# Wide attention: value products of two key tiles back to back in every second step, instead of one in each step

## The chip, the cores and the metric

One NeuronCore of a Trainium2 chip runs the whole program. The metric is the device time of one execution in microseconds (us).

## The reference, cut to what matters

The program is four layers of a decoder, each a cross-attention and a feed-forward part with residuals, over x of 8 batches, 512 tokens and 256 features in f32. The change lies in the cross-attention of the third layer, with 16 heads of 64 features each:

```
Q = split_heads(input_Q @ W_Q)
K = split_heads(input_K @ W_K)
V = split_heads(input_V @ W_V)
scores = jnp.einsum('bhsd,bhtd->bhst', Q, K) / np.sqrt(D_K)
attn = jax.nn.softmax(scores, axis=-1)
value = jnp.einsum('bhst,bhtd->bhsd', attn, V)
value = value.transpose(0, 2, 1, 3).reshape(b, s, HEADS * D_K)
return value @ W_O
```

## The kernel before

The stage is `wide_attention_stage`. Its unit of work is a pair of heads of one batch, n = (b, g): two heads of 64 features fill the 128 rows of a tile. There are 8 pairs in a batch and 8 batches, 64 pairs. Batch 0 and batch 7 are written out, batches 1 to 6 are a loop (`batches`, lines 299 to 303).

All engines run their own program and meet on semaphores; the order on each engine is written out by hand. For one pair, TensorE does four steps s = 0 to 3, one for each tile of 128 keys (`pair`, lines 460 to 495):

- `scores_T(n, s)` (L397): scores with keys on the partitions, for both heads, into the only buffer `ps_t`. VectorE's `shift` (L608) takes it from there, adding the spread-out negative maximum, into `exps[s]`, and ScalarE's `exp` (L537) follows in place.
- `scores(n + 2, s)` (L376): the plain scores of the pair two further on, of which VectorE's `take_max` (L588) only needs the maximum.
- `attend(.., i)` (L410): the value product, the values of key tile i times `exps[i]`, added up over the four key tiles in the one buffer `ps_o`. It waits for `exp_done` of that tile; for i = 0 also for the values and for `inverted` of the pair before, since VectorE's reciprocal reads `ps_o`.
- Beside them stand the works of other pairs. In step 0: `turn_max` (L382), half of `output` of the pair two before (L434), `sums` of the pair before (L419), and half of the max spread of the next pair (L387). In step 1: the other half of the spread and of the output, and the q projection of the pair three further on (L355). In step 2 the k projection (L355), in step 3 the values of the next pair (L364). All of these projections, turns and spreads use the one buffer `ps_m` in turn; each waits (`mixed`, line 439) until ScalarE or VectorE has taken the one ahead of it.

`sums(last)` puts the softmax denominators into `ps_o`. It waits until ScalarE has copied the raw heads out of there (`copy_raw`, L543, which itself waits for the fourth value product through `valued`), and until GpSimd has added up the exponentials (`add_keys`, L324). VectorE's `invert` (L616) then takes the reciprocal; in VectorE's queue it stands between `split_max` (L594 to L598) of step 0 and `shift(n, 1)`. ScalarE's order in step 1 is: take the first spread, `exp(n, 1)`, take the second spread (L532), and in step 2 it begins with the q projection (L518).

The value product of a key tile comes one step behind its scores: `attend(n, s - 1)` in steps 1 to 3, and key tile 3 of the pair before in step 0. `shift(n, i)` waits on `valued` until the product of the pair before has read `exps[i]`.

A matrix product in f32 is two matmul instructions. The scores use half of the array's rows for each head (form 64*128), the value products and the sums half of its columns (form 128*64), the projections and outputs the whole.

Of the kernel before, what the change touches and what calls it, by code (L numbers as in the profile page):

```python
# [16 lines left out]
QT = S // P  # L17
# [210 lines left out]
def wide_attention_stage(nc, C, w):  # L228
# [12 lines left out]
    with ExitStack() as ctx:  # L241
# [32 lines left out]
        def no(n):  # L274
            return n[0] * G + n[1]

        def is_first(n):
            return isinstance(n[0], int) and n == (0, 0)
# [4 lines left out]
        def on(n, d):  # L283

            b, g = n
            b, g = b + (g + d) // G, (g + d) % G
            if isinstance(b, int) and not 0 <= b < B:
                return None
            return b, g
# [15 lines left out]
        with nc.Block() as block:  # L305
# [41 lines left out]
            def _(pe):  # L347
# [3 lines left out]
                def project(n, m):  # L351
                    b, g = n
                    of = C.nT if m == "q" else C.ctxT
                    for i in range(DK):
                        ins = nc.tensor.matmul(ps_m[:], W[m][:, i, g * P:(g + 1) * P], of[:, i, batch_cols(b)],  # L355
                                               start=(i == 0), stop=(i == DK - 1))
                    ins.then_inc(filled, 1)

                def values(n):
                    b, g = n  # L360
                    pe.wait_ge(kv_staged, b + 1)
                    for t in range(QT):
                        for i in range(DK):
                            ins = nc.tensor.matmul(ps_m[:, t * P:(t + 1) * P], kv_chunk[:, i, t * P:(t + 1) * P],  # L364
                                                   W["v"][:, i, g * P:(g + 1) * P], start=(i == 0), stop=(i == DK - 1))
                    ins.then_inc(filled, 1)

                def scores(n, t):
                    m, u = no(n), n[1] % 4
                    if t == 0:  # L370
                        pe.wait_ge(qk_ready, 2 * m + 2)
                    if t or not is_first(n):
                        pe.wait_ge(maxed, m * QT + t)
                    for h in range(HG):
                        own = slice(h * HD, (h + 1) * HD)
                        ins = nc.tensor.matmul(ps_s[:, h * S:(h + 1) * S], q[u][own, t * P:(t + 1) * P], k[u][own, :],  # L376
                                               start=True, stop=True)
                    ins.then_inc(scored, 1)

                def turn_max(n):  # L380
                    pe.wait_ge(maxed, (no(n) + 1) * QT)
                    nc.tensor.transpose(ps_m[:, :P], neg_max[n[1] % 2][:], C.ident[:]).then_inc(filled, 1)  # L382

                def spread_max(n, h):
                    pe.wait_ge(max_split, no(n) + 1)
                    for t in range(QT):
                        ins = nc.tensor.matmul(ps_m[:, t * P:(t + 1) * P], chosen[:, t * HG + h, :], max_parts[:],  # L387
                                               start=True, stop=True)
                    ins.then_inc(filled, 1)

                def scores_T(n, i):
                    m, u = no(n), n[1] % 4
                    if i or not is_first(n):
                        pe.wait_ge(shifted, m * QT + i)
                    for h in range(HG):
                        own = slice(h * HD, (h + 1) * HD)
                        ins = nc.tensor.matmul(ps_t[:, h * S:(h + 1) * S], k[u][own, i * P:(i + 1) * P], q[u][own, :],  # L397
                                               start=True, stop=True)
                    ins.then_inc(scored_T, 1)

                def attend(n, i):
                    m = no(n)
                    pe.wait_ge(exp_done, m * QT + i + 1)
                    if i == 0:
                        pe.wait_ge(v_ready, m + 1)
                        if not is_first(n):
                            pe.wait_ge(inverted, m)
                    for h in range(HG):
                        own = slice(h * HD, (h + 1) * HD)
                        ins = nc.tensor.matmul(ps_o[own, :], v[n[1] % 2][:, i, own], exps[i][:, h, :], start=(i == 0),  # L410
                                               stop=(i == QT - 1))
                    ins.then_inc(valued, 1)

                def sums(n):
                    m = no(n)
                    pe.wait_ge(raw_copied, m + 1)
                    pe.wait_ge(totalled, (m + 1) * (QT - 1))
                    for h in range(HG):
                        ins = nc.tensor.matmul(ps_o[h * HD:(h + 1) * HD, :], C.ones[:, :HD], total[:, h, :], start=True,  # L419
                                               stop=True)  # L420
                    ins.then_inc(summed, 1)

                def output(n, half):
                    b, g = n
                    if half == 0:
                        pe.wait_ge(normalised, no(n) + 1)
                        if g == 0:
                            if not (isinstance(b, int) and b == 0):
                                pe.wait_ge(out_taken, b * 2)
                            for x in range(2):  # L430
                                nc.tensor.matmul(ps_a[:, x * 512:(x + 1) * 512], none16[:],
                                                 chosen[:, :QT, :].rearrange("r t c -> r (t c)"), start=True, stop=True)
                    for t in (2 * half, 2 * half + 1):
                        ins = nc.tensor.matmul(ps_a[:, t * D:(t + 1) * D], headsT[g % 2][:, t * P:(t + 1) * P], wo[:, g, :],  # L434
                                               start=False, stop=True, skip_group_check=True)
                    ins.then_inc(out_added, 1)

                def mixed(n, use):
                    pe.wait_ge(taken, uses(n, use))
# [20 lines left out]
                def pair(n):  # L460
                    last, before, following, far = on(n, -1), on(n, -2), on(n, 1), on(n, AHEAD)
                    for s in range(QT):
                        scores_T(n, s)
                        if on(n, 2) is not None:
                            scores(on(n, 2), s)
                        if s:
                            attend(n, s - 1)
                        elif last is not None:
                            attend(last, QT - 1)
                        if s == 0:  # L470
                            if following is not None:
                                mixed(n, "turn")
                                turn_max(following)
                            if before is not None:
                                output(before, 0)
                            if last is not None:
                                sums(last)
                            if following is not None:
                                mixed(n, "spread0")
                                spread_max(following, 0)  # L480
                        if s == 1:
                            if following is not None:
                                mixed(n, "spread1")
                                spread_max(following, 1)
                            if before is not None:
                                output(before, 1)
                            if far is not None:
                                mixed(n, "q")
                                project(far, "q")
                        if s == 2 and far is not None:  # L490
                            mixed(n, "k")
                            project(far, "k")
                        if s == 3 and following is not None:
                            mixed(n, "v")
                            values(following)

                def batch(b):
                    for g in range(G):
                        pair((b, g))

                batches(batch, pe)
                n = (B - 1, G - 1)
                attend(n, QT - 1)
                for half in range(2):
                    output(on(n, -1), half)
                sums(n)
# [2551 lines left out]
```

## Time and profile before

| | |
|---|---|
| three runs, median (lowest to highest) | 6612.28 us (6611.53 to 6627.45) |
| the profiled execution, own time | 6611.86 us |
| its span | 6609.9 us |
| mean granted TensorE clock, whole span | 0.875 |
| TensorE busy (matmul), whole span | 4940.7 us, 75% |
| VectorE busy | 3713.4 us, 56% |
| ScalarE busy | 2084.1 us, 32% |
| GpSimd busy | 1914.6 us, 29% |
| wide attention, first to last value product | 2904.5 to 4380.0 us |

The span is from the first to the last instruction on the core; the execution's own time has little around it. In the rows PE is TensorE (PEld its weight loads), DVE is VectorE, ACT is ScalarE, POOL is GpSimd. PEclk is the share of full clock that TensorE was granted: 1.00 is 2.4 GHz and 0.50 is 1.2 GHz. The ends of matmuls are modelled and overlap the next start, so starts are the better measure. "idle before" is the time that the engine had stood when the instruction began, and what released it.

### The profile page before, as it was taken

How to read it: one execution, taken by the hardware profiler on the slowest of the kernel's cores; microseconds unless marked ns; L12 is line 12 of the kernel's file. 1: busy time of each engine (PE TensorE's matmuls, PEld its weight loads, DVE VectorE, ACT ScalarE, POOL GpSimd, SP SyncE). 2: the span in 40 equal slices, each digit the busy share in tenths (PEclk: the TensorE clock that was granted, in tenths of full speed). 3: DMA queues.
4: the chain of work that ended last, by engine and by line, in shares of the span. 5: the costliest groups of instructions: out<-in, count | busy, mean ns of one | idle time of the engine just before them, and what ended most of it. 6: DMA issues, size and time to landing. Idle time of an engine off the chain costs nothing. (4 is left out here: it accounts for less than half of the span.)

```text
span 6609.9 us, 88384 instructions
## 1 busy us (share of the span) xinstructions
PE 4940.7 (75%) x26716; PEld 2500.1 (38%) x26716; DVE 3713.4 (56%) x7228; ACT 2084.1 (32%) x3735; POOL 1914.6 (29%) x1734
## 2 busy tenths in 40 slices
PE   5888888847839994669999999965699938886241
PEld 3555555425613332333333333333233314443131
DVE  3877878840137665645555555555566655554501
ACT  2222222112316553223333333320365613443010
POOL 1666666613221110013333333320111101110043
PEclk8999999968959997879999999987799969998566
DMA  4333333214522220000000000000222212221034
GB/s 126 87 88 86 84 86 89 78 36 161 177 55 68 65 64 18 0 26 1 0 0 0 0 0 0 0 5 0 62 67 63 48 42 56 64 61 25 1 112 103
DMA packets 267548, 348.00 MB, mean 53 GB/s; under 512 B 109048, under 2 KB 192122, under 8 KB 262204
## 3 DMA queue, kind: packets, MB, share of 16 engines
q1 hardware_dynamic: 226620, 250.92, 13.9%
q0 software_dynamic: 40704, 94.24, 5.0%
q8 instruction: 124, 2.03, 0.1%
q14 instruction: 100, 0.82, 0.0%
HBM read 252.99 MB, written 90.70 MB: 52 GB/s over the span
## 5 line engine op out<-in xcount | busy, mean ns | idle before, releaser
L2563 DVE TENSOR_REDUCE neg_max<-ps_scores 128x1 f32<-128x512 f32 (+3 forms) x1536 | 917.0, 621 | 578.2 <-PE ps_scores L2209 316.6
L2433 ACT ACTIVATE exps<-ps_scores_T 128x512 f32<-128x512 f32 (+3 forms) x1536 | 798.2, 543 | 869.5 <-PE ps_scores_T L2224 506.1
L1424 POOL DMA_INDIRECT gathered<-kv_table,row_index x768 | 791.0, 1030 | 499.7 <-DVE sampled L1837 231.9
L2209 PE MATMUL ps_scores<-k_stack,q_stack 96*128 96x512 bf16 (+4 forms) x1536 | 570.5, 373 | 116.3 <-DVE neg_max L2563 88.7
L608 DVE TENSOR_TENSOR exps<-ps_scores_T,max_spread 128x1024 f32<-128x1024 f32 x256 | 309.5, 1209 | 563.9 <-PE ps_scores_T L397 435.9
L1617 PE MATMUL ps_picked<-ctx_T,kv_parts 128*64 128x512 bf16 x5376 | 612.3, 383 | 8.8 <-DVE ctx_T L1814 5.6
L2224 PE MATMUL ps_scores_T<-q_stack,k_stack 98*128 98x512 bf16 (+4 forms) x1536 | 555.5, 363 | 53.3 <-DMA q_stack<-max_parts 25.6
L1814 DVE TENSOR_SCALAR ctx_T<-index_all,key_numbers 128x1024 bf16<-128x1024 f16 x896 | 383.1, 490 | 191.8 <-PE ps_picked L1617 142.7
L537 ACT ACTIVATE exps<-exps 128x1024 f32<-128x1024 f32 x256 | 270.6, 1057 | 586.2 <-DVE exps L608 586.2
L324 POOL TENSOR_TENSOR total<-total,exps 128x1024 f32<-128x1024 f32 x128 | 300.7, 2349 | 393.8 <-ACT exps L537 393.8
L1617 PEld LDWEIGHTS ps_picked<-ctx_T,kv_parts 128*64 128x64 bf16 x5376 | 293.8, 110 | 306.4 <-issue 41.2
L199 PE MATMUL turned<-ident,normed 128*128 128x128 f32 x576 | 119.0, 385 | 358.5 <-DVE normed L163 268.1
L2240 PE MATMUL ps_out<-exps,v 128*32 128x512 f32 (+3 forms) x3072 | 381.3, 569 | 1.7 <-ACT exps L2433 1.7
L410 PE MATMUL ps_out<-exps,v 128*64 128x512 f32 x1024 | 278.0, 620 | 95.1 <-DVE recip L616 93.7
L2224 PEld LDWEIGHTS ps_scores_T<-q_stack,k_stack 98*128 98x128 bf16 (+1 forms) x1536 | 149.7, 98 | 513.3 <-ACT exps L2433 348.4
L588 DVE TENSOR_REDUCE neg_max<-ps_scores 128x2 f32<-128x1024 f32 x256 | 310.6, 1213 | 33.7 <-PE ps_scores L376 33.7
L2143 POOL TENSOR_TENSOR rest<-q_full,q_parts 128x512 f32<-128x512 f32 x48 | 55.5, 1156 | 898.7 <-ACTq L2414 607.1
L397 PE MATMUL ps_scores_T<-q,k 64*128 64x512 f32 x1024 | 293.9, 642 | 0.3 <-DVE exps L608 0.3
L2209 PEld LDWEIGHTS ps_scores<-k_stack,q_stack 96*128 96x128 bf16 (+1 forms) x1536 | 152.4, 99 | 316.8 <-DVE neg_max L2563 209.9
L376 PE MATMUL ps_scores<-k,q 64*128 64x512 f32 x1024 | 268.9, 596 | 3.8 <-DVE neg_max L588 3.1
L616 DVE RECIPROCAL recip<-ps_out 128x512 f32<-128x512 f32 x64 | 214.9, 3357 | 84.1 <-PE ps_out L419 84.1
L199 PEld LDWEIGHTS turned<-ident,normed 128*128 128x128 f32 x576 | 102.7, 203 | 374.3 <-DVE normed L163 280.3
(443 smaller groups left out, 8185.2 us busy)
## 6 DMA issues: line engine op xcount, KB each, us to landing
index_all<-index_rows SPq DMA_DIRECT2D x224, 256.0 KB, 3.3
q_parts_dram<-q_parts SPq DMA_DIRECT2D x144, 128.0 KB
k_parts_dram<-k_parts SPq DMA_DIRECT2D x144, 128.0 KB
q_stack<-q_parts_dram SPq DMA_DIRECT2D x96, 192.0 KB
k_stack<-k_parts_dram SPq DMA_DIRECT2D x96, 192.0 KB
kv_table<-kv_rows SPq DMA_DIRECT2D x128, 128.0 KB
gathered<-kv_table,row_index POOLq DMA_INDIRECT x768, 2.6
q_stack<-q_parts_dram SPq DMA_DIRECT2D x96, 128.0 KB
```

The costliest lines, as they stand in the source:

```text
L324: nc.gpsimd.tensor_tensor(total[:], first[:], exps[i][:], ALU.add).then_inc(totalled, 1)
L397: ins = nc.tensor.matmul(ps_t[:, h * S:(h + 1) * S], k[u][own, i * P:(i + 1) * P], q[u][own, :], start=True, stop=True)
L588: nc.vector.tensor_reduce(neg_max[n[1] % 2][:, t * HG:(t + 1) * HG], ps_s[:].rearrange("p (h k) -> p h k", h=HG), AX_X, ALU.max, negate=Tr ...
L608: nc.vector.tensor_tensor(exps[i][:], ps_t[:].rearrange("p (h k) -> p h k", h=HG), max_spread[n[1] % 2][:], ALU.add).then_inc(shifted, 1)
L1424: nc.gpsimd.indirect_dma_start(got[x][:, t, n - pen[hp], h, :], None, table[u][hp // 2], bass.IndirectOffsetOnAxis(ap=row_idx[u][:, t, hp, ...
L1617: ins = nc.tensor.matmul(bank[h * CW:(h + 1) * CW, :], tab[:, c, 2 * hp + h, part, :], hot[:, n, c, h * S:(h + 1) * S], start=(c == 0 and ...
L1814: nc.vector.tensor_scalar(hot[:, n, c, :], idxb[n][:], of_chunk[:, c:c + 1], None, ALU.is_equal) \
L2209: ins = nc.tensor.matmul(ps_s[u % 2][:, :keys(t)], stack["q"][c][:MAX_ROW, hh, t * P:(t + 1) * P], stack["k"][c][:MAX_ROW, hh, :keys(t)], ...
L2224: ins = nc.tensor.matmul(ps_t[u % 2][:, q0:], stack["k"][c][:ROWS, hh, i * P:(i + 1) * P], stack["q"][c][:ROWS, hh, q0:], start=True, stop ...
L2240: ins = nc.tensor.matmul(ps_o[h * VW:(h + 1) * VW, q0:], v[c][:, i, (g % 2) * HQ + h, :], exps[i % 2][:, h, q0:], start=(i == 0), stop=(i ...
L2433: nc.scalar.activation(exps[i % 2][:, h, q0:], ps_t[u % 2][:, q0:], ACT.Exp).then_inc(exp_done, 1)
L2563: nc.vector.tensor_reduce(neg_max[ahead[1] % 2][:, u:u + 1], ps_s[u % 2][:, :keys(t)], AX_X, ALU.max, negate=True).then_inc(maxed, 1)
```

## The change

In `pair`, step 2 does the value products of this pair's key tiles 0 and 1, and step 0 those of the previous pair's key tiles 2 and 3. Steps 1 and 3 do none. At the end, the last pair's products 2 and 3 follow together. The arithmetic, the operands and the other engines' programs stay.

```diff
@@ -463,10 +463,12 @@
                         scores_T(n, s)
                         if on(n, 2) is not None:
                             scores(on(n, 2), s)
-                        if s:
-                            attend(n, s - 1)
-                        elif last is not None:
-                            attend(last, QT - 1)
+                        if s == 2:
+                            attend(n, 0)
+                            attend(n, 1)
+                        elif s == 0 and last is not None:
+                            attend(last, 2)
+                            attend(last, 3)
                         if s == 0:
                             if following is not None:
                                 mixed(n, "turn")
@@ -500,7 +502,8 @@
 
                 batches(batch, pe)
                 n = (B - 1, G - 1)
-                attend(n, QT - 1)
+                attend(n, 2)
+                attend(n, 3)
                 for half in range(2):
                     output(on(n, -1), half)
                 sums(n)
```

## Rows read from the trace of the kernel before

**Rows 1.** Busy us by stretch, in the stage: length, PE, PEld, DVE, ACT, POOL, then PEclk.

```profile
3600.00:3800.00 200.00, 183.91 (x793) 76.45 (x791) 113.22 (x97) 64.48 (x86) 71.09 (x35) 0.99 0.00 0
```

**Rows 2.** Order of time, one looped pair: start, us, engine, line, what, idle before.

```profile
3526.93 1.13 PE L397 MATMUL ps_scores_T<-q,k 64*128 64x512 f32 x4
3527.47 0.19 PEld L376 LDWEIGHTS ps_scores<-k,q 64*128 64x128 f32 x2 [0.23 <-issue]
...
3527.90 0.19 PEld L376 LDWEIGHTS ps_scores<-k,q 64*128 64x128 f32 x2 [0.24 <-issue]
...
3528.85 1.08 PE L410 MATMUL ps_out<-exps,v 128*64 128x512 f32 x4
...
3530.59 0.58 ACT L543 ACTIVATE heads_T<-ps_out 128x512 f32<-128x512 f32 x1
...
3531.31 1.08 PE L419 MATMUL ps_out<-total,ones 128*64 128x512 f32 x4 [0.25 <-ACT heads_T L543]
...
3532.43 3.36 DVE L616 RECIPROCAL recip<-ps_out 128x512 f32<-128x512 f32 x1 [1.15 <-PE ps_out L419]
...
3532.45 0.69 PE L397 MATMUL ps_scores_T<-q,k 64*128 64x512 f32 x1
...
3535.93 1.08 PE L410 MATMUL ps_out<-exps,v 128*64 128x512 f32 x4 [1.45 <-DVE recip L616]
...
3536.94 0.39 PE L387 MATMUL ps_mixed<-max_parts,chosen 40*128 40x128 bf16 x4
...
3537.27 1.13 PE L434 MATMUL ps_added<-w_o,heads_T 128*128 128x256 f32 x4
3537.86 0.58 ACT L532 ACTIVATE max_spread<-ps_mixed 128x512 f32<-128x512 f32 x1
...
3538.49 0.30 PEld L355 LDWEIGHTS ps_mixed<-normed_T,w_q 128*128 128x128 f32 x2 [0.50 <-ACT max_spread L532]
...
3540.41 1.13 PE L397 MATMUL ps_scores_T<-q,k 64*128 64x512 f32 x4
...
3547.17 1.08 PE L410 MATMUL ps_out<-exps,v 128*64 128x512 f32 x4
...
3548.18 2.05 PE L364 MATMUL ps_mixed<-w_v,kv_chunk 128*128 128x128 f32 x16
...
3550.16 1.13 PE L397 MATMUL ps_scores_T<-q,k 64*128 64x512 f32 x4
```

**Rows 3.** Order of time on PE, a pair of the first batch (written out, not looped).

```profile
2990.32 1.13 PE L397 MATMUL ps_scores_T<-q,k 64*128 64x512 f32 x4
...
2994.37 1.08 PE L419 MATMUL ps_out<-total,ones 128*64 128x512 f32 x4
```

**Rows 4.** Order of time, step 0 of the first pair of a looped batch.

```profile
3503.30 1.13 PE L397 MATMUL ps_scores_T<-q,k 64*128 64x512 f32 x4
...
3508.08 1.08 PE L419 MATMUL ps_out<-total,ones 128*64 128x512 f32 x4
```

**Rows 5.** Busy time by stretch: the first and the last of four low-clock stretches.

```profile
3466.30:3469.70 3.40, 3.40 (x7) 1.55 (x6) 0.26 (x1) 0.71 (x2) 2.34 (x1) 0.50 0.00 0
...
4029.50:4032.90 3.40, 3.40 (x7) 1.97 (x8) 0.55 (x1) 1.00 (x2) 2.34 (x1) 0.50 0.00 0
```

**Rows 6.** Order of time on PE, the pair with the first low-clock stretch.

```profile
3467.27 3.13 PE L355 MATMUL ps_mixed<-normed_T,w_q 128*128 x4
3470.33 1.13 PE L397 MATMUL ps_scores_T<-q,k 64*128 64x512 f32 x4
```

**Rows 7.** Busy time by stretch, two stops of PE in other stages.

```profile
2741.20:2743.90 2.70, 0.09 (x2) 0.05 (x2) 1.71 (x4) 2.06 (x4) 0.00 (x0) 0.78 0.00 0
2744.00:2746.00 2.00, 2.00 (x11) 1.40 (x10) 0.22 (x1) 0.00 (x0) 0.00 (x0) 0.50 0.00 0
...
676.20:679.60 3.40, 0.07 (x3) 0.05 (x1) 2.89 (x7) 0.91 (x3) 2.21 (x3) 1.00 0.08 19
679.60:683.00 3.40, 3.40 (x32) 2.92 (x34) 3.10 (x9) 2.23 (x5) 2.77 (x3) 1.00 0.44 93
```

## The prediction

> **What bounds the kernel now.** I read the page first: the share of busy time by engine, then the 40 slices. The change touches TensorE's order in one stage only, the wide attention between about 2900 and 4380 us, so the next view is the busy time by stretches inside that stage. There TensorE is busy for 183.91 of 200 us and VectorE for 113.22 [rows 1], at a granted clock of 0.99. That reads as a TensorE bound, and a reader might conclude that any saved TensorE work is saved time. The order of time in one pair of heads says otherwise, so I read that third [rows 2].
>
> One pair takes 23.23 us, from the transposed scores of step 0 at 3526.93 to the next ones at 3550.16. It has two halves of different kinds.
>
> First half, 3526.93 to 3538.49 (11.56 us), is a chain through three engines: the value product of the last key tile at 3528.85, ScalarE's copy of the raw heads at 3530.59, the sums at 3531.31, the reciprocal of 3.36 us on VectorE at 3532.43, then shift, exponential and ScalarE's second max spread at 3537.86, and only then the q projection at 3538.49. TensorE waits three times in it: 0.25 us before the sums, 1.45 us before the value product of step 1, 0.50 us before q [rows 2]. From sums to q it is 7.18 us, and none of that is TensorE's pace.
>
> Second half, 3538.49 to 3550.16 (11.67 us), has no wait of TensorE in it: q, step 2, k, step 3, v run back to back.
>
> **What the change costs, part by part.** Per pair, four value products stay four; nothing is added or removed, no DMA moves, and the waits in front of the products are for exponentials that are ready a step or more ahead. Nobody waits for the later products 0 to 2 either: VectorE's shift into the same buffer comes two steps after product 2. Only the raw copy, which counts product 3, follows at once. The two products of key tiles 0 and 1 stand together in step 2, those of 2 and 3 in the next pair's step 0.
>
> What a value product costs alone: 3547.17 to 3548.18, 1.01 us [rows 2]. It is two passes. A pass (both heads side by side) takes 0.43 us where the array's shape does not change: two loads stand at 3527.47 and the next two at 3527.90 [rows 2]. So 0.86 of the 1.01 us is work and 0.15 is the price of entering and leaving the other shape. I take 0.86 for a product that follows another one. The bounds are 0.43 (if its passes shared the array with the first product's) and 1.01 (if nothing is saved).
>
> Step 1 loses its product, 1.01 us. It stood behind the 1.45 us wait for the reciprocal and ahead of a 0.50 us wait for ScalarE [rows 2]. Worth nothing: q still waits for the chain from the sums, 7.18 us. What was work becomes idle time.
>
> Steps 2 and 3: step 2 grows by 0.86, step 3 shrinks by 1.01. Both lie in the half that TensorE sets: -0.15 us per pair.
>
> Step 0 grows by 0.86, ahead of the transposed max, the output product and the sums; the sums release the reciprocal, so this is the head of the long chain. Some of it is covered: TensorE waited for the raw copy here. How far TensorE could go by itself shows in the first batch, where nothing holds it up: scores at 2990.32, sums at 2994.37, 4.05 us [rows 3], against 4.38 us here (3526.93 to 3531.31) [rows 2]. The cover is 0.33 us, so the sums come 0.53 us later (4.91 us after the scores). The copy must now wait for the second product too, which ends near 3.85 us after the scores; with 0.58 us of copy [rows 2] that is 4.5, ahead of 4.91, so TensorE is the last to come. What is late next is everything behind the sums: reciprocal, shift of step 1, exponential, spread, q.
>
> Sum per looped pair: +0.53 - 0.15 = +0.38. Where there is no cover the step costs 0.86 - 0.15 = +0.71: in the first and last batch [rows 3] and in the first pair of each batch, where two zeroing products make TensorE late already (3503.30 to 3508.08, 4.78 us, no wait) [rows 4]. With 42 looped pairs at 0.38, 6 first pairs at 0.71 and some 13 pairs outside the loop at 0.71: 16.0 + 4.3 + 9.2 = 29.5 us.
>
> **The clock.** The second term comes from the new idle time. In step 1 TensorE now runs its scores (1.92 us for the two blocks, 3526.93 to 3528.85), the max spread (0.33, 3536.94 to 3537.27) and the output product (1.13) [rows 2] without a stop, about 3.3 us from 3532.45, and then stands until q, 6.04 us after that start: an unbroken stop of 2.7 us in place of stops of 1.45 and some 0.1 us (0.50 us as the loads count it). In the trace of before the granted clock drops to 0.50, the 1.2 GHz level, four times in the looped pairs, each for 3.4 us, the first at 3466.3 and the last at 4029.5 [rows 5]; the first begins 1.0 us ahead of its pair's q [rows 6], so behind these stops. What one drop costs: q runs from 3467.27 to 3470.33 [rows 6], 3.06 us instead of 1.92 (3538.49 to 3540.41) [rows 2], so 1.14; at most half of 3.4, 1.7. I take 1.4, between them, as a longer stop lets more of the slow time fall on work. How often: elsewhere a stop of 2.6 us of the 2.7 shown was followed by 1.2 GHz, a stop of 3.3 of the 3.4 shown was not [rows 7]. So neither never nor always; I take 55 in 100 of some 62 pairs, 34 drops, 30 more than before: 30 x 1.4 = 42 us. The bounds are no more drops (0) and nearly all pairs (55 more, 77 us).
>
> [...]
>
> Total against the profiled execution, whose own time is 6611.9 us (span 6609.9, the median of the three runs 6612.3, so no correction): 6611.9 + 29.5 + 42 = 6683 us.
>
> **The rivals.**
> A, the forecast: step 0 delays the sums and the clock drops in part of the pairs. 6650 to 6720 us.
>
> B, delay without more drops: the longer stop falls where the clock does not react. 6612 + 29.5 = 6641 us, 6633 to 6650. For it: the stop of 3.3 us without a drop [rows 7]. Against it: four drops already with shorter stops.
>
> C, nothing that can be measured: the sums wait for the copy and not for TensorE even now, or step 0's addition is otherwise covered. Then -0.15 stays in steps 2 and 3 and perhaps as much in step 0: 62 x 0.30 = 18 us less at the best, 6593 to 6632. Against it: the cover is 0.33 us and 0.86 is added. The Trainium skill, "TensorEngine Tiling (Array Packing)", section "Key Properties", says that a change of the tiling mode drains TensorE; by that rule alone fewer changes make the kernel faster, and the trace agrees that a change has a price, 0.15 us per isolated product, but it stands beside a 0.53 us delay.
>
> D, faster: the passes of a second product run beside those of the first, so that it costs 0.43. Step 0 then adds 0.43 - 0.33 = 0.10, steps 2 and 3 give 1.01 - 0.43 = 0.58 back: 0.48 x 62 = 30 us less, 6582 us. It decides as soon as the second product costs under 0.67 us (0.67 - 0.33 against 1.01 - 0.67). Against it: two heads already share each 0.43 us pass, and passes of the scores, which are the same kind of pair, follow at 0.43 [rows 2].
>
> E, drops in nearly every pair: above 6718 us.
>
> **How the numbers follow.** A 0.64, B 0.21, C 0.06, D 0.04, E 0.05. About 0.3% (20 us) is what a measurement of this kernel tells from no change: below 6592 is faster, above 6632 slower. D lies in the first and C mostly between: faster 0.04, same 0.06, slower 0.90. The range takes A and B, from B's lower part to A's upper bound: 6634 to 6718. It leaves out C, D and E, 0.15.
>
> **What would show it.** Right: the sums start 4.9 us after the scores of step 0 and no longer wait for the raw copy; q follows 7.2 us after the sums; from q to the next scores it is 11.5 us; value products come as eight matmuls whose second half starts 0.86 us after the first; an undisturbed pair takes 23.6 us; one stop of about 2.7 us ahead of q in every pair, and a mean clock in the stage below 0.95. Wrong: sums still at 4.4 us (C), a second product at 0.43 us (D), a stage clock that stays at 0.99 (B).

## The result and the profile after

The changed kernel takes 6700.06 us (median of four runs, 6696.92 to 6724.84), the kernel before 6611.9 us in the same comparison. The ratio is 1.014, with a 95% interval of 1.0125 to 1.0156: 88 us slower, where 71 were forecast, inside the range of 6634 to 6718. The profiled execution took 6700.4 us with a span of 6698.4.

First the order of time of one looped pair of the changed kernel in which the clock did not fall, which answers to [rows 2].

```profile
3399.55 1.13 PE L397 MATMUL ps_scores_T<-q,k 64*128 64x512 f32 x4
...
3401.46 1.94 PE L410 MATMUL ps_out<-exps,v 128*64 128x512 f32 x8
...
3403.33 0.33 PE L382 MATMUL ps_mixed<-ident,neg_max 128*128 128x128 f32 x1
...
3403.53 0.60 ACT L546 ACTIVATE heads_T<-ps_out 128x512 f32<-128x512 f32 x1
...
3404.46 1.08 PE L419 MATMUL ps_out<-total,ones 128*64 128x512 f32 x4
...
3407.47 0.39 PE L387 MATMUL ps_mixed<-max_parts,chosen 40*128 40x128 bf16 x4
...
3407.79 1.13 PE L434 MATMUL ps_added<-w_o,heads_T 128*128 128x256 f32 x4
...
3411.65 1.98 PE L355 MATMUL ps_mixed<-normed_T,w_q 128*128 x4 [2.73 <-ACT max_spread L535]
...
3415.48 1.94 PE L410 MATMUL ps_out<-exps,v 128*64 128x512 f32 x8
...
3417.35 1.98 PE L355 MATMUL ps_mixed<-ctx_T,w_k 128*128 x4
...
3421.18 2.05 PE L364 MATMUL ps_mixed<-w_v,kv_chunk 128*128 128x128 f32 x16
...
3423.16 1.13 PE L397 MATMUL ps_scores_T<-q,k 64*128 64x512 f32 x4
```

The pair takes 23.61 us instead of 23.23. The two value products stand as one group of eight matmuls and take 1.87 us until the next work (3401.46 to 3403.33): 1.01 + 0.86. The sums come 4.91 us after the scores, and the row shows no wait in front of them any more; the raw copy was done at 3404.13. From sums to q it is 7.19 us, as before. From q to the next scores it is 11.51 instead of 11.67. And in front of q stands the unbroken stop, 2.73 us, where before there were 1.45 and 0.1.

Then the busy time by stretches of the same kernel, which answers to [rows 1] (the number behind POOL's is PEclk).

```profile
3000.00:3200.00 200.00, 178.00 (x780) 77.91 (x778) 109.32 (x93) 63.63 (x83) 69.74 (x34) 0.97 0.00 1
3200.00:3400.00 200.00, 177.93 (x740) 76.64 (x740) 106.41 (x90) 61.25 (x80) 65.81 (x34) 0.93 0.00 0
3400.00:3600.00 200.00, 177.92 (x775) 76.81 (x772) 109.66 (x95) 63.52 (x83) 69.07 (x34) 0.97 0.00 0
3600.00:3800.00 200.00, 177.92 (x741) 76.72 (x739) 106.33 (x89) 61.53 (x80) 67.41 (x33) 0.93 0.00 0
```

The granted clock was 0.99 there; now it is 0.93 to 0.97, 0.95 on average, and fewer scores and products are done in each 200 us. A single fall, in order of time and by stretches:

```profile
3455.10 1.13 PE L434 MATMUL ps_added<-w_o,heads_T 128*128 128x256 f32 x4
3458.95 3.78 PE L355 MATMUL ps_mixed<-normed_T,w_q 128*128 x4 [2.73 <-ACT max_spread L535]
3462.67 2.08 PE L397 MATMUL ps_scores_T<-q,k 64*128 64x512 f32 x4
```

```profile
3457.90:3464.80 6.90, 5.85 (x10) 2.29 (x12) 0.55 (x1) 1.60 (x3) 2.35 (x1) 0.51 0.00 0
3464.80:3473.30 8.50, 8.50 (x40) 3.78 (x38) 4.71 (x4) 2.71 (x3) 2.57 (x2) 1.00 0.00 0
```

The low stretch begins within the stop and lasts 6.8 us, not 3.4. The q projection takes 3.72 us to the next scores instead of 1.91, those scores 1.86 to the second block instead of 0.96 (3462.67 to 3464.53 in the same view). That pair ends at 3473.31, 26.46 us after it began at 3446.85: 2.85 us lost.

**Where the 88 us went.** From the first scores of the first looped batch to those of the last batch it was 1124.7 us (3081.95 to 4206.68) and is 1187.9 us (3102.57 to 4290.44): 63 us in six batches. A looped batch with no fall in it takes 186.6 us in the order of before (3275.46 to 3462.04 in the filled run of that order, e6 below) and 189.9 in the new one (eight pairs of e5 below, its stop at the way back left out), so 3.3 x 6 = 20 us of the 63 are order and 43 are clock. The rest stands in the first batch, 15 us (162.7 to 177.8 from its second pair on: 7 x 0.71 = 5 order, 10 clock), in the last one, 2.6, and outside the pairs, some 8, of which 5.4 came ahead of the stage's first scores, where nothing was changed; that start lies between 2894.7 us (e1) and 2911.0 us (e9) in the runs. Order makes about 28 us, the clock about 53.

### The profile page after: what moved, and what is told of

The parts are those of the page before. It is cut to its first block and busy times, and to the rows that moved or that the text cites. A ratio compares the mean times of both kernels' runs of the same rounds, so it can differ in the third digit from the quotient of the medians.

```text
span 6698.4 us, 88390 instructions
## 1 busy us (share of the span) xinstructions
PE 4960.2 (74%) x26716; PEld 2531.1 (38%) x26716; DVE 3717.4 (55%) x7228; ACT 2090.0 (31%) x3735; POOL 1912.9 (29%) x1734
## 5 line engine op out<-in xcount | busy, mean ns | idle before, releaser
L355 PE MATMUL ps_mixed<-normed_T,w_q 128*128 (+1 forms) x256 | 177.2, 830 | 182.4 <-ACT max_spread L535 167.1
L397 PE MATMUL ps_scores_T<-q,k 64*128 64x512 f32 x1024 | 308.0, 670 | 5.6 <-DVE exps L611 5.6
L410 PE MATMUL ps_out<-exps,v 128*64 128x512 f32 x1024 | 251.0, 611 | 1.4 <-ACT exps L540 1.4
```

## The experiments

The theory: a pair is a chain through the reciprocal up to q, in which only what stands ahead of the sums counts, then a half that TensorE sets; and a longer stop ahead of q makes the clock fall more often. All comparisons are with the kernel before on the same chip.

**One half of the change alone: step 0 (e1).**

```diff
-                        if s:
+                        if s in (1, 2):
                             attend(n, s - 1)
-                        elif last is not None:
-                            attend(last, QT - 1)
+                        elif s == 0 and last is not None:
+                            attend(last, 2)
+                            attend(last, 3)
...
-                attend(n, QT - 1)
+                attend(n, 2)
+                attend(n, 3)
```

> Only half of the change: key tiles 2 and 3 together in step 0, key tiles 0 and 1 one per step (steps 1 and 2) as before. Theory (two halves of a pair: a chain through the reciprocal up to q, then TensorE alone; the clock falls because of the longer stop ahead of q): step 0 delays the sums by 0.53 us in 42 pairs and by 0.86 in 19, step 3 gives 1.01 us back in all, the stop ahead of q stays as before and so does the clock. 42 x 0.48 + 19 x 0.15 = 23 us less than before: about 6589, sums 4.9 us after the scores of step 0, stage clock 0.99. Rival (pairing as such costs, in step 0 as in step 2): about half of the 88 us of the change, 6656.

Measured 6581.78 us against 6611.07, ratio 0.9962 (0.9948 to 0.9976): 29 us faster. The order of time of one pair and the busy time by stretch of this kernel:

```profile
3395.59 1.13 PE L397 MATMUL ps_scores_T<-q,k 64*128 64x512 f32 x4
...
3400.51 1.08 PE L419 MATMUL ps_out<-total,ones 128*64 128x512 f32 x4
...
3405.14 1.08 PE L410 MATMUL ps_out<-exps,v 128*64 128x512 f32 x4 [1.45 <-DVE recip L618]
...
3407.70 1.98 PE L355 MATMUL ps_mixed<-normed_T,w_q 128*128 x4
...
3418.35 1.13 PE L397 MATMUL ps_scores_T<-q,k 64*128 64x512 f32 x4
```

```profile
3400.00:3600.00 200.00, 185.82 (x810) 78.22 (x809) 116.21 (x99) 66.16 (x87) 73.43 (x36) 1.00 0.00 0
```

The sums are as late as with the whole change (4.92 us), the stop for the reciprocal is as short as before, step 3 is 1.01 us shorter (10.65 us from q to scores) and the clock does not fall between 2950 and 4300 us. A pair takes 22.76 us. The gain is 6 us more than expected, and the four falls of the kernel before, some 5 us, are gone. The rival, that pairing as such costs, falls: this half gains.

**The other half alone: step 2 (e2).**

```diff
-                        if s:
-                            attend(n, s - 1)
-                        elif last is not None:
-                            attend(last, QT - 1)
+                        if s == 2:
+                            attend(n, 0)
+                            attend(n, 1)
+                        elif s == 3:
+                            attend(n, 2)
+                        elif s == 0 and last is not None:
+                            attend(last, 3)
```

> The other half alone: key tiles 0 and 1 together in step 2, key tile 2 in step 3 and key tile 3 in the next pair's step 0 as before. Theory: step 2 grows by 0.86 us in the half that TensorE sets, step 1 gives back nothing since q waits for the chain anyway: 62 x 0.86 = 53 us; the stop ahead of q is 2.7 us as with the whole change, so the clock falls as there, some 55 us: about 6720, slower than the whole change, with the sums still 4.4 us after the scores. Rival (the delay of the sums in step 0 is what costs): nothing in step 0 moved, so close to before, 6612 to 6630. Rival (fewer changes of shape save time wherever they are): under 6612.

Measured 6763.74 us against 6611.07, ratio 1.0226 (1.0206 to 1.0246): 153 us slower, 44 more than expected. Order of time and busy time by stretch:

```profile
3469.32 1.13 PE L397 MATMUL ps_scores_T<-q,k 64*128 64x512 f32 x4
...
3473.69 1.08 PE L419 MATMUL ps_out<-total,ones 128*64 128x512 f32 x4 [0.25 <-ACT heads_T L546]
...
3480.87 2.53 PE L355 MATMUL ps_mixed<-normed_T,w_q 128*128 x4 [2.72 <-ACT max_spread L535]
```

```profile
3400.00:3600.00 200.00, 177.88 (x699) 73.96 (x700) 98.24 (x84) 57.53 (x76) 64.16 (x32) 0.90 0.00 0
```

The sums are where they were, 4.37 us after the scores, so the rival of step 0 falls; the stop of 2.7 us is there with its low clock. A pair without a fall takes 24.07 us, 0.85 more than before, so order costs what was expected, some 52 us. The other 100 are the clock, where 55 were expected: 0.90, the lowest of all runs. Behind a stop as long as in the whole change it fell in 50 of the 58 pairs from the third on, there in 25. Why it falls twice as often here was not tried.

In pairs without a fall the two halves add up to the whole: -0.46 us and +0.85 against +0.39 (22.76, 24.07 and 23.61, all against 23.22). Their times do not: -29 + 153 is 124, not 88. The difference is the clock.

**Filling the stop (e3, e4, e5, e6, e8).** If the clock is the loss, useless matmuls in the stop must give it back. First eight more rounds of the second max spread in the changed kernel, and four more in the kernel before, there moved ahead of the value product.

```diff
-                    for t in range(QT):
+                    for t in list(range(QT)) * times:
                         ins = nc.tensor.matmul(ps_m[:, t * P:(t + 1) * P], chosen[:, t * HG + h, :], max_parts[:],
...
-                                spread_max(following, 1)
+                                spread_max(following, 1, 9)
```

> The changed kernel, with the second max spread of step 1 done nine times over instead of once (the same values into the same place), which fills 1.8 us of the 2.7 us stop ahead of q with matmuls that nobody needs. Theory (the clock): no more falls in the looped pairs, stage clock 0.99, and what is left is the delay by order alone: about 30 us over the kernel before, 6640. Rival (the clock costs little, the time is lost to order and waits): no gain, 6700 or some us more.

> The kernel before, with the second max spread of step 1 moved ahead of the value product and done five times over, which fills 1.1 us of the 1.45 us stop for the reciprocal. Theory: the four falls of the clock in the loop go, 4 x 1.2 = 5 us, 6607. With the run of the changed kernel so filled it gives the price of the order alone, 30 us or a little more. Rival (the fill itself costs or gains): over 6620 or under 6595.

e3 took 6659.24 us against 6611.07, ratio 1.0069 (1.0052 to 1.0086); e4 6622.75, ratio 1.0015 (1.0001 to 1.003). e3 gives 41 us back, not 60, and e4 loses 12 instead of gaining 5. With 0.94 us of its stop left, e3 kept seven falls of 3.4 us in the 58 pairs, where none was expected. In both a new stop, 1.6 to 2.0 us, appeared five times where a looped batch ends and TensorE goes back to the loop's head; this is e3:

```profile
3490.78 1.13 PE L397 MATMUL ps_scores_T<-q,k 64*128 64x512 f32 x4 [1.74 <-issue]
```

It waits for nothing that the profile shows. So the same again with fewer instructions: nine matmuls of 512 columns in the changed kernel (e5), five in the kernel before (e6), five in the changed kernel (e8).

```diff
+                def fill(times):
+                    for _ in range(times):
+                        nc.tensor.matmul(ps_m[:], none16[:], chosen[:, :QT, :].rearrange("r t c -> r (t c)"), start=True, stop=True)
...
                                 mixed(n, "spread1")
+                                fill(9)
                                 spread_max(following, 1)
```

> The changed kernel with the stop ahead of q filled in another way: nine bf16 matmuls of 512 columns of zeros into the buffer that the second max spread overwrites, instead of eight more spreads. In the first filled run the loop's way back cost TensorE 1.6 to 1.7 us in each batch, with no low clock and no wait shown. Theory (the clock is the rest of the loss, the way back is the price of many more instructions): no fall in the looped pairs, no stop at the way back, 23.6 us in an undisturbed pair, total about 6642, 30 us over before. Rival (a fall of the clock does not matter much): 6659 or more, as in the first filled run.

> The kernel before with five such matmuls in its stop of 1.45 us for the reciprocal. Theory: the four falls go and nothing comes at the loop's way back: 5 us under before, 6606. Rival (filling costs by itself): over 6615 again as in the first filled run of the kernel before (6623).

> The changed kernel with five matmuls of 512 columns in the stop ahead of q instead of nine, as many as the kernel before took without a stop at the loop's way back. Theory: the stop of 1.6 us at the way back comes with the number of instructions in the loop and goes; the rest of the stop is 1.6 us, about as long as before, so the clock falls rarely. 6642 to 6648, pairs of 23.6 us. Rival (the way back stops because of the filling's place, not its number): 6652 again. Rival (the clock needs the whole stop filled): 6660 to 6700.

e5: 6653.82 us against 6614.63, ratio 1.0063 (1.0042 to 1.0085). e6: 6614.51, ratio 1.0004 (0.9991 to 1.0016). e8: 6669.27 against 6616.21, ratio 1.0082 (1.0057 to 1.0106). Of e5, order of time around one way back, and a stretch:

```profile
3468.73 2.10 PE L393 MATMUL ps_mixed<-chosen,none 40*128 40x512 bf16 x9
...
3472.90 1.98 PE L355 MATMUL ps_mixed<-normed_T,w_q 128*128 x4 [0.78 <-ACT max_spread L540]
...
3486.08 1.13 PE L401 MATMUL ps_scores_T<-q,k 64*128 64x512 f32 x4 [1.60 <-issue]
```

```profile
3400.00:3600.00 200.00, 191.08 (x847) 83.09 (x845) 110.53 (x94) 64.80 (x84) 71.25 (x36) 1.00 0.00 1
```

With 0.78 us of stop left the clock stays up but for two falls of 3.4 us (at 3305.2 and 4168.8), and the other pairs between two ways back take 23.6 to 23.8 us (24.3 for the third of a batch). The whole change costs 39 us then, 12 more than expected of e5. Five stops of 1.54 to 1.88 us at the way back, 8.6 together, are part of them, which leaves 30 for the order. That is the term of the forecast, and 49 us (88 to 39, each against the kernel before on its chip) is what the filling gave back, its own stops already taken off. In e6 there is no fall among the looped pairs and one such stop (2.14 us, at 4024.0), and the time is that of before: four falls, 5 us, are too little to be told. e8, with as many extra matmuls as e6, stopped at all five ways back (1.63 to 2.43 us, 10.8 together).

What goes with that stop is in the record of the DMA queues. From 3300 to 4000 us, in the changed kernel:

```profile
DMA packets 0, 0.00 MB, mean 0 GB/s; under 512 B 0, under 2 KB 0, under 8 KB 0
```

In e5, in the same window (packets, MB, share):

```profile
q8 instruction: 31, 0.51, 0.3%
```

Queue q8, which loads instructions in packets of 16 KB (0.51 MB in 31), moves nothing in this window of the six kernels without filling, and 31 to 35 packets in that of e3, e4, e5 and e8. At each of the 21 ways back that have the stop, one begins within the 5 us ahead of TensorE's restart; at the 34 that have none, none does. So the stop goes with a loading of the loop's instructions. With nine or more extra matmuls a pair it comes at every way back, with five at one of five (e6) or at all (e8). Five is the edge here, and e8's expectation was wrong in taking it for few enough. That TensorE waits for these packets is argued from their times; no view shows the wait.

e8 also kept falls, with 1.65 us of stop left: 41 us of low clock in 58 pairs against 133 in the changed kernel. Its time lies in the range of the second rival, that the whole stop must be filled, but the stops at the way back are part of it.

**The step 0 half with the sums first (e7), and the whole change with the sums first (e9).** In both, the first half of the output product goes behind the sums.

```diff
-                            if before is not None:
-                                output(before, 0)
                             if last is not None:
                                 sums(last)
+                            if before is not None:
+                                output(before, 0)
```

> Key tiles 2 and 3 together in step 0, 0 and 1 one per step (as in the faster half), and the first half of the output product moved behind the sums. Theory (what stands on TensorE ahead of the sums sets the long chain): the sums come when the raw copy ends, 4.7 us after the scores instead of 4.9, and 4.7 instead of 5.6 in the third pair of each batch, where two zeroing matmuls move with the output; the output falls into the wait for the reciprocal. 53 x 0.2 + 8 x 0.9 = 18 us less than that half alone: 6564. Rival (the output delays the scores of step 1 and through them q): 6582 or more.

> The whole change, with the first half of the output product behind the sums. Theory: the sums come when the raw copy ends, 4.7 us after the scores, so a pair without a fall is 4.7 + 7.2 + 11.5 = 23.4 us; the output product, about 0.9 us, moves into the stop ahead of q, which shrinks from 2.7 to some 1.7 us, so most falls of the clock go without any filling. Against the looped pairs of before (23.35 on average) that is no loss: 6612 to 6630. Rival (the falls come from the pairing, not from the length of the stop): still some 55 us of falls, 6670 or more.

e7 took 6559.9 us against 6614.63, ratio 0.9916 (0.9899 to 0.9934): 55 us faster than before, the fastest of all. Order of time of one pair:

```profile
3419.61 1.13 PE L397 MATMUL ps_scores_T<-q,k 64*128 64x512 f32 x4
...
3424.32 1.08 PE L419 MATMUL ps_out<-total,ones 128*64 128x512 f32 x4 [0.60 <-ACT heads_T L545]
...
3428.95 1.08 PE L410 MATMUL ps_out<-exps,v 128*64 128x512 f32 x4 [0.39 <-DVE recip L618]
...
3431.51 1.98 PE L355 MATMUL ps_mixed<-normed_T,w_q 128*128 x4
```

The sums come 4.71 us after the scores and wait for the raw copy again; the output fills the wait for the reciprocal, which is 0.39 us instead of 1.45; q is still 7.19 us behind the sums.

e9 took 6633.68 us against 6616.21, ratio 1.0024 (1.001 to 1.0037), 17 us slower than before and just above what was expected. A pair without a fall takes 23.41 us, near the 23.3 of the pairs of before on average (186.6 us for eight); the stop ahead of q is shorter, 1.66 us in most pairs and 1.75 in the one shown, and the clock higher:

```profile
3422.08 1.98 PE L355 MATMUL ps_mixed<-normed_T,w_q 128*128 x4 [1.75 <-ACT max_spread L535]
```

```profile
3400.00:3600.00 200.00, 182.20 (x796) 79.10 (x796) 111.42 (x94) 65.53 (x85) 71.22 (x36) 0.99 0.00 0
```

The low clock is down from 133 to 41 us in 58 pairs with no useless work at all. The rival, that the pairing itself brings the falls, does not hold: with the same pairing they go from 25 to 12. In those 58 pairs the falls grow with the longest stop of a usual pair: none at 0.60 us (e7), 2 at 0.78 (e5), 7 at 0.94 (e3), 9 and 12 at 1.65 and 1.66 (e8, e9), 25 at 2.73 (the whole change). The length does not settle it alone: at 1.45 us there are four in the kernel before and none in e1, and at 2.72 there are 50 in e2.

## Why the prediction was right, and where its size was off

- **Not a TensorE bound everywhere.** Right. The busy share of 92% hid a chain. The product taken out of step 1 was worth nothing (e2: 1.01 us less work there, q still 7.18 us behind the sums).
- **Step 0.** 4.91 us from scores to sums were forecast and 4.91 measured, with the raw copy no longer last; 5.64 in the third pair of each batch (4.78 + 0.86). The prediction and [rows 4] call that pair the first; the two zeroing products belong to the output of the pair two before, so the third has them. There is one such pair a batch either way, so the sum stands.
- **Steps 2 and 3.** -0.15 forecast, -0.16 measured. A second product costs 0.86 us, as the rows of the scores had said; rival D, 0.43, falls. The Trainium skill, "TensorEngine Tiling (Array Packing)", section "Key Properties", has a change of mode drain TensorE; the trace agrees that a change of form has a price, 0.15 us per product that stands alone. That a drain takes it, no run here shows.
- **Order in sum.** 29.5 us forecast; about 28 by the undisturbed pairs, 30 by e5. Rivals B and C fall, B because the clock did fall.
- **The clock.** Right as a mechanism, too small as a term: 42 us forecast, about 53 measured. The step that failed is the one that gave a fall at most 3.4 us, so 1.7 us of loss, since the four in the looped pairs of before lasted that long. Of 25 low stretches in the 58 pairs from the third on, 14 lasted 6.8 us, and the one shown cost 2.85. They were fewer than 34 and longer, about 2.3 us of loss each instead of 1.4: 133 us of low clock in all against 14 before. So two errors partly cancel, and that the term came so near is in part luck. Worked out from the views by stretch it is the same: a mean of 0.95 between 3000 and 3800 is a tenth of the time at 0.50. The prediction named a mean below 0.95 as a sign; it lies on that edge. The trace of before had a long fall to read, in the last batch, behind a stop of 2.31 us (order of time, then busy time by stretch):

```profile
4349.52 1.17 PE L410 MATMUL ps_out<-exps,v 128*64 128x512 f32 x4 [2.31 <-DVE recip L616]
...
4350.40:4357.20 6.80, 6.80 (x20) 2.44 (x18) 1.28 (x2) 2.19 (x3) 2.68 (x2) 0.50 0.00 0
```

- The Trainium skill, "TensorE: Matmul & The Clock Gate", section "Why this matters for your kernels", asks that idle gaps between bursts be kept under a length that no stop of a looped pair here passes. The runs differ from it, and they decide: the clock fell behind stops of 2.73 us in 25 of 58 pairs, and at times behind 1.65 and 1.66 us (e8, e9). Nor does it go pair by pair: with the same stop of 2.73 us the clock held in one pair (3411.65) and fell in another (3458.95).

That filled kernels gave the loss back shows the clock's part. Why a low stretch lasts 3.4 us in one pair and 6.8 in the next was not tried. It does not look like chance: in the changed kernel the same three pairs of every second batch fall for 6.8, 6.8 and 3.4 us (from 3331.7, 3727.6 and 4123.6).

## What to carry to other kernels

Before moving work out of a wait, ask which half of the loop it leaves and which it enters: work that stood beside a longer chain was free here, and the same work cost its full time where its engine set the pace. Split a change and run the halves: here one half gained 29 us and the other lost 153, and the better half with one more move gained 55. A stop that merges from pieces on TensorE can cost more than the pieces, since the clock fell behind it here far more often; useful work moved into the stop (the output product in e9) gave most of the loss back, 88 us down to 17. Useless work gave back less, and it made the loop longer, which brought stops at the way back.

## What was not expected of the hardware

- Low-clock stretches of 6.8 us, entered within a stop of 2.7 us, where those in the loop of before lasted 3.4 us.
- Twice as many falls behind the same stop: 25 of 58 pairs in the whole change (2.73 us), 50 in e2 (2.72 us).
- A stop of TensorE of 1.5 to 2.4 us at each of five ways back to the loop's head in four filled kernels (e3, e4, e5, e8), and at one in e6, with a granted clock of 1.00 in e5 around it and no wait in the profile. A packet of the instruction queue goes ahead of each. The kernels without filling go back with no such stop and no such packet.
